# Keys and values of the second attention layer projected during the first, with the first layer's value matmuls in 64-column halves

**Trace summary.** The page is one execution under the profiler, slowest core; times in us unless marked ns, Lnnn a source line. Parts: engine busy times, 40 slices in busy tenths (PEclk is TensorE's granted clock), DMA queues, the critical chain, the costliest instruction groups (busy, mean ns, idle before and its releaser), DMA issues. The chain is left out here.

```text
span 1093.4 us, 29860 instructions
## 1 busy us (share of the span) xinstructions
PE 978.4 (89%) x8590; PEld 866.5 (79%) x8590; DVE 670.8 (61%) x2171; ACT 590.1 (54%) x2537; POOL 413.7 (38%) x670
## 2 busy tenths in 40 slices
PE   3787999999999389999589999999999999999985
PEld 2676888888888289999478888888888888888874
DVE  5656888888887612222256666576566666666652
ACT  1556787778877223333155564555555545555551
POOL 4113444344433401111344454444444544544421
PEclk9988999999999779999789999999999999999998
DMA  4785444444442212222100000000000000000000
GB/s 125 213 245 159 134 129 121 122 129 129 124 127 79 64 49 72 68 67 73 36 16 11 19 14 15 19 14 15 19 15 15 14 15 19 14 15 19 12 6 8
DMA packets 101230, 69.97 MB, mean 64 GB/s; under 512 B 10655, under 2 KB 95331, under 8 KB 101190
## 3 DMA queue, kind: packets, MB, share of 16 engines
q1 hardware_dynamic: 93534, 55.58, 17.5%
q0 software_dynamic: 5776, 12.99, 3.7%
q10 hardware_dynamic: 1880, 0.92, 0.3%
HBM read 39.67 MB, written 29.78 MB: 64 GB/s over the span
## 5 line engine op out<-in xcount | busy, mean ns | idle before, releaser
L552 ACT ACTIVATE PR<-bank,nmx 128x128 f32<-128x128 f32 x1024 | 361.5, 375 | 113.8 <-issue 105.5
L552 ACT ACTIVATION_READ_ACCUMULATOR PR<-bank,nmx 128x1 f32 x1024 | 220.6, 215 | 0.0
L707 DVE TENSOR_REDUCE nmx<-bank 128x4 f32<-128x512 f32 x256 | 169.8, 684 | 73.4 <-PE bank L1151 58.8
L305 POOL TENSOR_TENSOR PR<-PR,rden 128x512 f32<-128x512 f32 x128 | 133.8, 1045 | 94.3 <-DVE rden L712 91.5
L1012 PE MATMUL bank<-PT,YT 128*128 128x128 f32 x1024 | 139.5, 281 | 14.5 <-ACT PT L560 14.5
L983 PE MATMUL bank<-ident,PR 128*128 128x128 f32 x1024 | 152.1, 277 | 0.0
L983 PEld LDWEIGHTS bank<-ident,PR 128*128 128x128 f32 x1024 | 126.4, 146 | 29.0 <-issue 17.7
L1012 PEld LDWEIGHTS bank<-PT,YT 128*128 128x128 f32 x1024 | 128.0, 196 | 15.2 <-ACT PT L560 15.2
L1133 PE MATMUL bank<-XCT,wqk 128*128 128x128 f32 x1024 | 124.1, 281 | 0.9 <-ACT XCT L544 0.9
L1133 PEld LDWEIGHTS bank<-XCT,wqk 128*128 128x128 f32 x1024 | 121.0, 198 | 1.6 <-ACT XCT L544 1.6
L265 POOL TENSOR_SCALAR veps<-mv 128x1 f32<-128x1 f32 x128 | 28.4, 222 | 213.2 <-DVE mv L281 191.5
(11 more groups left out here) (174 smaller groups left out, 1772.7 us busy)
## 6 DMA issues: line engine op xcount, KB each, us to landing
expert_outputs<-HF SPq DMA_DIRECT2D x32, 256.0 KB
expert_outputs<-HF SPq DMA_DIRECT2D x64, 128.0 KB
KBD<-expert_outputs SPq DMA_DIRECT2D x128, 64.0 KB
QS<-expert_outputs SPq DMA_DIRECT2D x32, 256.0 KB
PR<-expert_inputs SPq DMA_DIRECT2D x36, 128.0 KB, 2.0
expert_outputs<-PR POOLq DMA_DIRECT2D x35, 128.0 KB, 2.0
CX<-in_ctx_dram SPq DMA_DIRECT2D x64, 64.0 KB, 1.9
w<-in_L_ffn_w_dram SPq DMA_DIRECT2D x1, 2048.0 KB, 9.5
```

Source lines behind the costliest of these rows:

```text
L305: nc.gpsimd.tensor_tensor(unit, unit, rden[:, p, G * g:G * g + G].unsqueeze(2).broadcast_to([P, G, P]), ALU.mult).then_inc(s["nm"], 1)
L552: last = nc.scalar.activation(PR[:, g, j * P:(j + 1) * P], S_BANK[g % 2][:, j * P:(j + 1) * P], ACT.Exp, bias=nmx[:, p, h:h + 1], accum_ou ...
L707: nc.vector.tensor_reduce(nmx[:, p, G * g:G * g + G], S_BANK[g % 2][:].rearrange("p (j k) -> p j k", j=G), AXX, ALU.max, negate=True).then ...
```

**Timings so far.**

- time, median of 3 (lowest to highest): 1093.21 us (1091.78 to 1093.91)
- profiled execution: its time, its span: 1095.03 us, 1093.4 us
- busy: TensorE, its weight loads: 978.4 us (89%), 866.5 us (79%)
- busy: VectorE, ScalarE, GpSimd: 670.8 us (61%), 590.1 us (54%), 413.7 us (38%)
- mean granted TensorE clock: 0.966
- HBM read, written: 39.67 MB, 29.78 MB

**Task.**

```python
x = x + L0_attn(layernorm(x), ctx)   # 16 heads of 8, key mask, biases
x = x + L0_ffn(layernorm(x))         # 8 experts, best 2 per token, 128-512-128, relu
x = x + L1_attn(layernorm(x), ctx)   # 16 heads of 64: kv = ctx @ Wkv (128 x 2048), query mask
x = x + L1_ffn(layernorm(x))         # 128-512-128, relu, biases
```

**Change tried.** In `step0` TensorE projects the second layer's values (two matmuls of 512 columns) and keys (eight of 128 columns) of item n+1 through one PSUM bank; ScalarE copies the value halves, VectorE the key halves, and two stores per item (512 KB each) put them in DRAM. `step1` loads them instead of projecting, transposing and copying them; it projects queries only. The first layer's value matmuls use 64 columns of weights and write one half of the output's partitions, even heads to one half, odd heads to the other; they run together late in the step, from four kept units instead of two. The large loads of the start are cut up; some stand between shorter loops, into which `over_steps` now cuts the middle of `step0`. Some setup (zeroing, bias rows) moves to later steps. In `step1` the output projection now stands ahead of the feed-forward's second matmuls.

```diff
-def over_steps(engine, step, first, last, ahead, behind=2):
+def over_steps(engine, step, first, last, ahead, behind=2, between=None):
     loop_start = (behind + 1) // 2
     loop_end = (NB - 1 - ahead) // 2
     for n in range(first, 2 * loop_start):
         step(n, n % 2)
-    with engine.Fori(loop_start, loop_end) as i:
-        step(i * 2, 0)
-        step(i * 2 + 1, 1)
+    cuts = list(range(loop_start, loop_end, 3)) + [loop_end] if between else [loop_start, loop_end]
+    for k, (low, high) in enumerate(zip(cuts, cuts[1:])):
+        if between:
+            between(k)
+        with engine.Fori(low, high) as i:
+            step(i * 2, 0)
+            step(i * 2 + 1, 1)
+    if between:
+        between(len(cuts) - 1)
...
+        kv_dram = nc.dram_tensor("second_layer_kv", (NB, 2, P, INNER), FP32, kind="Internal").ap()
...
+        O_BANK = bank[4][:, 3 * P:4 * P]
...
-        VZ = YT
+        VZ = YT[:, :, 0:PAIRS, :].rearrange("p a k (m w) -> p a (k m) w", w=DH1)
...
+        V_OUT, K_OUT = (wide[:, PAIRS * (1 + i):PAIRS * (2 + i), :].rearrange("p k s -> p (k s)") for i in range(2))
...
-        PT = sb("PT", [P, 2, G * P])
         PTC = w1[:, 0:NU, :]
+        PT0 = [YT[:, g // 2, PAIRS + 4 * (g % 2):PAIRS + 4 * (g % 2) + 4, :].rearrange("p j s -> p (j s)") for g in range(NU)]
...
+            sp.dma_start(X[:, 0:2, :], x_v[:, 0:2, :]).then_inc(ld_x0, 16)
             for src, i in ((wq0, 0), (wk0, 1)):
                 sp.dma_start(nat0[:, i, :], src).then_inc(ld_w0, 16)
-            sp.dma_start(X[:, 0:2, :], x_v[:, 0:2, :]).then_inc(ld_x0, 16)
...
+                    sp.dma_start(wv1[:], wkv1[:, INNER:]).then_inc(ld_kv, 16)
+                    sp.dma_start(wqk1[:, 1, :], wkv1[:, 0:INNER]).then_inc(ld_kv, 16)
...
-                    sp.dma_start(X[:, 8:20, :], x_v[:, 8:20, :]).then_inc(ld_x, 16)
-                    sp.dma_start(mk_bc[:, 4 * P:], flat_mask[4 * P:].partition_broadcast(P)).then_inc(ld_x, 16)
+                    sp.dma_start(mk_bc[:, 4 * P:12 * P], flat_mask[4 * P:12 * P].partition_broadcast(P)).then_inc(ld_mk, 16)
                 if n == 0:
-                    sp.dma_start(X[:, 20:, :], x_v[:, 20:, :]).then_inc(ld_x, 16)
+                    sp.dma_start(X[:, 8:14, :], x_v[:, 8:14, :]).then_inc(ld_x2, 16)
+                if n == 1:
+                    sp.dma_start(X[:, 14:20, :], x_v[:, 14:20, :]).then_inc(ld_x2, 16)
+                if n == 2:
+                    sp.dma_start(mk_bc[:, 12 * P:], flat_mask[12 * P:].partition_broadcast(P)).then_inc(ld_x3, 16)
                     sp.dma_start(mq_i[:], mask_queries).then_inc(ld_mq, 16)
-                if n == 1:
-                    sp.dma_start(w1[:], moe_w1.rearrange("e d h -> d e h")).then_inc(ld_ffn, 16)
-                if n == 2:
-                    sp.dma_start(w2[:], moe_w2.rearrange("e (c p) d -> p e c d", p=P)).then_inc(ld_ffn, 16)
                 if n == 3:
-                    for t, src in ((wqk1[:, 0, :], wq1), (wqk1[:, 1, :], wkv1[:, 0:INNER]), (wv1[:], wkv1[:, INNER:]),
-                                   (wout[:], wout1.rearrange("(c p) d -> p c d", p=P))):
-                        sp.dma_start(t, src).then_inc(ld_w1, 16)
+                    sp.dma_start(X[:, 20:26, :], x_v[:, 20:26, :]).then_inc(ld_x3, 16)
+
+            def late_loads(k):
+
+                if k == 0:
+                    sp.dma_start(X[:, 26:, :], x_v[:, 26:, :]).then_inc(ld_x3, 16)
+                if k in (0, 2):
+                    half = 4 * (k // 2)
+                    sp.dma_start(w1[:, half:half + 4, :], moe_w1[half:half + 4].rearrange("e d h -> d e h")).then_inc(ld_ffn, 16)
+                if k in (1, 3):
+                    half = 4 * (k // 2)
+                    sp.dma_start(w2[:, half:half + 4, :, :],
+                                 moe_w2[half:half + 4].rearrange("e (c p) d -> p e c d", p=P)).then_inc(ld_ffn, 16)
+                if k == 1:
+                    sp.dma_start(ys[2 * NB * P:, :].rearrange("(k p) d -> p k d", p=P),
+                                 zero[:].unsqueeze(1).broadcast_to([P, 2 * NE, P])).then_inc(rt["zeroed"], 16)
+                    sp.dma_start(fb1[:], ffn_b1.rearrange("(c p) -> p c", p=P)).then_inc(ld_ffn, 16)
+                if k == 2:
                     sp.dma_start(f1[:], ffn_w1).then_inc(ld_ffn, 16)
                     sp.dma_start(f2[:], ffn_w2.rearrange("(c p) d -> p c d", p=P)).then_inc(ld_ffn, 16)
-                    sp.dma_start(fb1[:], ffn_b1.rearrange("(c p) -> p c", p=P)).then_inc(ld_ffn, 16)
-                    sp.dma_start(ys[2 * NB * P:, :].rearrange("(k p) d -> p k d", p=P),
-                                 zero[:].unsqueeze(1).broadcast_to([P, 2 * NE, P])).then_inc(rt["zeroed"], 16)
+                if k == 4:
+                    for t, src in ((wqk1[:, 0, :], wq1), (wout[:], wout1.rearrange("(c p) d -> p c d", p=P))):
+                        sp.dma_start(t, src).then_inc(ld_w1, 16)
...
+                if exists(n):
+                    wait_apart(sp, (a["pjk"], 2 * n + 2))
+                    sp.dma_start(kv_dram[n, 0], K_OUT).then_inc(a["kst"], 16)
...
+                if exists(n + 1):
+                    wait_apart(sp, (a["pjv"], 2 * n + 4))
+                    sp.dma_start(kv_dram[n + 1, 1], V_OUT).then_inc(a["vst"], 16)
...
-                if exists(n + 2):
-                    load_ctx(sp, c, n + 2, p)
+                if exists(n + 1):
+                    wait(sp, c["s"], NU * n)
+                    sp.dma_start(KT1[:, 1 - p, :, :].rearrange("p k s -> p (k s)"), kv_dram[n + 1, 0]).then_inc(c[f"k{1 - p}"], 16)
+                if exists(n):
+                    wait(sp, c["pv"], NU * (n - 1))
+                    sp.dma_start(V1[:, p, :, :].rearrange("p h d -> p (h d)"), kv_dram[n, 1]).then_inc(c[f"v{p}"], 16)
...
+            def read_v_half(m, half):
+
+                act.wait_ge(a["pj"], 4 * m + half + 1)
+                if half == 0:
+                    wait_apart(act, (a["vst"], 16 * m))
+                nc.scalar.activation(V_OUT[:, 512 * half:512 * half + 512], bank[6][:], ACT.Copy).then_inc(a["pjv"], 1)
...
+                if exists(m):
+                    read_v_half(m, 0)
                 if exists(n):
                     exponentials(a, n, p, 1)
+                if exists(m):
+                    read_v_half(m, 1)
...
-                def read_v(half):
-                    act.wait_ge(c["v"], 2 * m + half + 1)
-                    wait(act, c["pv"], NU * (m - 1))
-                    nc.scalar.activation(V1[:, q, 8 * half:8 * half + 8, :], bank[5 + half][:].rearrange("p (h d) -> p h d", h=8),
-                                         ACT.Copy).then_inc(c["vc"], 1)
...
-                if exists(m):
-                    read_v(0)
-                if exists(n):
                     read_PT(c, n, 1)
-                if exists(m):
-                    read_v(1)
...
+            def late_inputs(k):
+
+                if k == 1:
+                    dve.wait_ge(ld_x3, 48)
...
+            def read_k_half(m, half):
+
+                dve.wait_ge(a["pj"], 4 * m + half + 3)
+                if half == 0:
+                    wait_apart(dve, (a["kst"], 16 * m))
+                nc.vector.tensor_copy(K_OUT[:, 512 * half:512 * half + 512], bank[6][:]).then_inc(a["pjk"], 1)
...
-                def read_y(g):
-                    dve.wait_ge(c["y"], NU * m + g + 1)
+                def read_q(half):
+                    dve.wait_ge(c["y"], 2 * m + half + 1)
                     wait(dve, c["s"], NU * (m - 1))
-                    nc.vector.tensor_copy(YT[:, q, G * g:G * g + G, :].rearrange("p h s -> p (h s)"),
-                                          Y_BANK[g][:]).then_inc(c["yc"], 1)
+                    nc.vector.tensor_copy(QT1[:, q, G * half:G * half + G, :].rearrange("p h s -> p (h s)"),
+                                          bank[4 + 2 * half][:]).then_inc(c["yc"], 1)
...
-                    wait(pe, a[f"pt{g % 2}"], 2 * m + g // 2 + 1)
                     if g == 0:
+                        wait(pe, a["pt0"], 2 * m + 2)
+                        wait(pe, a["pt1"], 2 * m + 2)
                         pe.wait_ge(a["vc"], m + 1)
                         wait(pe, a["oT"], m)
+                        if exists(l):
+                            pe.wait_ge(a["qc"], l + 1)
                     for j in range(G):
                         h = G * g + j
-                        last = mm(bank[6][:, 0:P], VZ[:, p, h, :], PT[:, g % 2, j * P:(j + 1) * P],
-                                  start=(h == 0), stop=(h == NH - 1))
+                        last = mm(O_BANK[DH1 * (j % 2):DH1 * (j % 2) + DH1, :], VZ[:, p, h, :], PT0[g][:, j * P:(j + 1) * P],
+                                  start=(h < 2), stop=(h >= NH - 2))
                     last.then_inc(a["pv"], 1)
...
+                def second_layer_kv(f):
+
+                    if f == 0:
+                        if isinstance(n, int) and n == -1:
+                            pe.wait_ge(ld_kv, 32)
```

(153 more changed lines are left out.)

84 lines of the change are left out of this document (44 added, 40 removed).

**Predicted.** TensorE's work was taken to set both attentions' lengths: 1093 - 127 (second attention) + 58 (first) = 1024 us, put at 1030 us for softmax-chain waits; range 995 to 1068 us, chances faster 0.91, same 0.02, slower 0.07.

**After the run.** Run time went up by 2.0%.

The changed kernel takes 1115.93 us (median of 8 runs, 1111.61 to 1119.10) against 1093.82 us; the ratio is 1.0203, 95% interval 1.0182 to 1.0223. The interval lies clear of 1 and on both sides of 1.02: the kernel is slower, by about 2%.

The account below looks back on a forecast made before the run.

Parts of the forecast that it names:

- one PSUM bank passed between TensorE and its readers: First attention: one bank passing four times a step between TensorE and two readers adds waits; step taken as 11.7 us.
- The work term: First attention: TensorE gains 4.08 us a step, value matmuls fall from 4.23 to 1.97; busy time 9.2 to 11.1.
- Keys and values: Second attention: TensorE loses 1.88 us a step for keys and 2.20 us for values, 4.08 us together.
- waits of the softmax chain: Second attention: some of its gain turns into these waits, so 1030 us is said instead of the sum, 1024 us.
- The stores: First attention: they add 1 MB a step, about 90 GB/s; engines can take it, with longer round trips for heads' keys.
- The adverse case: Single store buffers and shared bank stall first attention to 14 us a step, second stops at 13.3: 1117 us, slower.
- Start and cuts: Kernel start and loops: smaller loads should save some us, cut loops may cost as much; taken as zero.

**Why the prediction was wrong.**

The prediction was 1030 us, faster, by this sum: the second attention's step falls by 4.0 us (-127 us), the first one's rises by 1.8 us (+58 us), a few us are lost to waits.

- **Main cause.** The first attention's step rose from 9.92 to 13.71 us, by 3.8 us instead of 1.8. The prediction named the mechanism, one PSUM bank passed between TensorE and its readers, and sized it wrong: to a TensorE busy time of 11.1 us it added 0.6 us of waits for the bank, a step of 11.7 us. The old step already held that much idle time without any shared bank (9.92 - 9.26 = 0.66 us, for VectorE's normalised rows of the router), so the bank got nothing in effect. The trace of the changed kernel shows 2.1 us of idle time a step ((150 - 127.0) / 150 of 13.71 us), 1.7 us of it at one place, where TensorE, which takes its matmuls in the order of the program, waits for ScalarE's copy of the first value half. With the two value copies moved earlier in ScalarE's order, and the same work and the same single bank, that wait is gone and the kernel took 1062.8 us, 53 us less than the change as made and 2.9% less than the kernel before. The wait, not the added work, makes the change slower. With the copies left out and the matmuls kept the kernel took 1056.2 us and the step was 11.9 us. TensorE's busy time was 11.6 us a step in the changed kernel and 11.2 us with the copies left out, against the 11.1 us predicted: of the 2.0 us that the step is too long, waits make 1.5 us.
- **What failed in the reading.** Busy shares were added up engine by engine, and each engine had room: ScalarE went from 7.8 to a predicted 9.1 us a step. But the order of ScalarE's work decides when its copy comes. In the kernel before, ScalarE already waited 17.3 us in 200 us for VectorE's queries ahead of this place, while TensorE waited for nothing on ScalarE there. That wait was free then; now TensorE stands behind it and behind one more copy:

```profile
ACT HF L572 <- DVE QF L750: 17.3, 19, 1.0
```

  The Trainium skill's page "Perfetto Trace Analysis", section "Matmuls", advises that independent matmul groups rotate through PSUM banks, so that the copies of one overlap the matmuls of the next. The 1.7 us wait at the single bank agrees with it; with the copies earlier in the reader's order the wait went without a second bank.
- **The work term came out right by luck.** For TensorE the prediction added 4.08 us of key and value matmuls and took off 4.23 - 1.97 = 2.26 us for the halved values, net 1.82 us, all from the busy time of groups. Both are over-read. In the old kernel's timeline a unit of eight records gives way to the next matmul after 0.89 us, so four units held TensorE 3.56 us; the 32 new records hold it 1.89 us. The saving is 1.67 us:

```profile
274.83 1.06 PE L1012 MATMUL bank<-PT,YT 128*128 128x128 f32 x8
275.72 0.38 PE L998 MATMUL bank<-mk_rows,ones 128*128 x1
...
283.86 1.97 PE L1080 MATMUL bank<-YT 128*64 128x128 f32 x32
285.75 0.39 PE L1063 MATMUL bank<-mk_rows,ones 128*128 x1
```

  The added matmuls, by the same reading, hold TensorE 3.50 us (with the copies left out, the next matmul starts 0.86 us after each of the two value matmuls and 0.89 us after a group of four for the keys). The net is 1.83 us: two errors cancelled. A group's busy time holds the tail of each pipelined burst, which overlaps the work behind it (1.06 us busy, 0.89 us held). The Trainium skill's page "Perfetto Trace Analysis", section "Identifying the Most-Contended Engine", says that TensorE's busy share is not a good measure of how close a kernel is to its peak, because pipelined instructions look smaller in the trace. Here the busy time of such groups was about 0.6 us a step larger than the time for which they held the engine, and the measurement decides.
- **The second attention gained 2.8 us a step, not 4.0** (16.70 to 13.91 us; 83.9 us in all instead of 127). Keys and values had been put at 4.08 us. TensorE's busy time fell by 3.45 us (195.84 / 200 of 16.70 to 185.50 / 200 of 13.91), and its idle time rose from 0.35 to 1.01 us a step, most of it a wait of 0.8 us (11.5 us in 14 steps) for the scaled probabilities, which the kernel before didn't have. The prediction did expect waits of the softmax chain, and allowed 6 us for them in all; the added idle time is 0.66 us in each of 32 steps, 21 us. With the scaling left out the step was 13.36 us and the kernel took 1094.7 us; another wait of that chain, for the exponentials, then showed. With eight unread matmuls of the keys' size put back, that wait for the scaling was gone, but the step rose by 1.5 us for 1.79 us of matmuls (1161.7 us): they filled little of it, since a wait for the residual sums took its place.
- **What held.** The stores are harmless in the change as made: without them the kernel took 1118.1 us, with them 1115.9. The adverse case named in the prediction, a first attention of 14 us a step beside a second of 13.3 us, 1117 us, is nearly what happened (13.7 and 13.9 us), but the single store buffers that it named have no part in it: the run without the stores left out the waits for them too.
- **Start and cuts** were taken as zero, but the first stretch came about 15 us cheaper than its steady steps say: 32 steps of 3.8 us more would cost 121 us, and it lost 106.2. The largest difference of that kind stands at the start: the first three steps between output projections took 16.5, 14.3 and 17.9 us in the kernel before and 12.5, 15.8 and 13.7 us after, though the later steps are longer. Without this the change would have been slower still. Which of the cut loads or moved setup did it, no run isolated. Of the cut loops only this shows: in the changed kernel two steps, ending at 177.3 and 205.6 us, are about 1 us longer than their neighbours.

**What to carry to other kernels.**

When work is moved under an engine that still has room, ask not only whether the shares add up but at what point of its fixed order the other engine will serve the new hand-over: a wait on that engine, harmless until then, becomes a wait of the busiest one. Put the copy that frees a shared bank ahead of any instruction that may wait. And when matmuls are taken out of a full TensorE, look at which waits they covered before counting their whole time as gain.

**What the hardware showed unexpectedly.**

Taking matmuls away made a kernel slower (one run each). With the projections of keys and values left out of the first attention (copies already left out) it took 1074.3 us, with them 1056.2 us. Without them TensorE stood still for about 2.5 us in each step, and the granted clock in 200 to 350 us was 0.90 instead of 1.00, with whole microseconds at 0.50, the lower of its two levels, soon after some of these gaps and in the middle of dense work. Steps with a mean clock of 1.00 took 11.4 to 12.1 us, the others, with 0.86 to 0.88, took 12.5 to 13.8 us. What else that run changed, stores that go out without waiting for the matmuls, was not tested apart.
